# Cross attention on eight cores: low halves of the probabilities moved to GpSimd, later query lanes to SyncE, table loads behind the last keys

## The chip, the cores and the metric

The kernel runs on all 8 cores of one Trainium2 chip. Each core computes one element of the batch with the same program and exchanges nothing with the others. The metric is the device time of one launch in microseconds, which is that of the slowest core.

Engines in the text: TensorE (PE), its weight loads (PEld), VectorE (DVE), ScalarE (ACT), GpSimd (POOL), and SyncE (SP), which only issues DMAs here.

## The reference

One Perceiver layer. Per core: `x` is 128 latents x 512, the context is 2048 tokens x 512, with a key padding mask.

```
x = x + cross_attention(query = layernorm(x), key = value = context, mask)   # 16 heads of 32
x = x + segment_attention(layernorm(x))                                      # every second key
x = x + expert_layer(layernorm(x))         # gated value and output experts, then a feed-forward
```

The change touches the first line alone:

```
q = layernorm(x) @ Wq + bq;  k = ctx @ Wk + bk;  v = ctx @ Wv + bv
attn = softmax(where(mask, q k^T / sqrt(32), -inf));  out = attn v @ Wo + bo
```

## The kernel before, in words

**Precision.** Products that need more than bfloat16 are made of split operands: a high half (the value rounded to bfloat16) and a low half (what is left). For the probabilities the float32 exponential goes to `probs`, the high half to `pT_parts[0]`, and the low half is `probs - high`, written to `pT_parts[1]` by one TENSOR_TENSOR of 128 x 512. Both its inputs lie in SBUF. That subtraction is the step called `low`.

**Heads, groups, blocks.** There are H = 16 heads in G = 4 groups of HG = 4, and 2048 keys in KC = 4 blocks of 512. Keys and values are projected for one group of heads at a time. Each head needs the score maxima of its rows (`score`, a 97 x 512 product per block, L624, reduced by VectorE, L785; `peak` puts the four blocks together). The negated maximum is sent into extra lanes of the query operand (`lanes`, L629, L727). Then the scores are formed again, transposed (`turn`, four products of 128 columns, L636), ScalarE takes the exponential twice (L737 to `probs`, L739 to the high half), `low` follows, and `values` multiplies with the values (L652). `gather` divides by the sum (L819 to L821). `heads` and `out` (L706) are the output projection, one group at a time.

**Order.** `cross_order()` writes all steps in one list, and every engine walks the same list and does its own part of each item. In it, `values` of a block stands behind `turn` two blocks later, and between the heads' steps stand halves of the key and value projections of the next groups (`k_half`, `k`, `v_half`, `v`; `k_split` and `v_split` are VectorE's part of them, L809 and L813). Scores run two heads ahead of `turn`. In heads HURRY = 10 and 11 the scores of two heads are made per head turned, so that heads 12 to 15 (the late heads) have none. In the late heads the high half of block 3 is not ScalarE's: VectorE makes it with a cast of `probs` (L798) and then the low half.

**Lanes.** `score` and `turn` read their operands from `q_lanes` and `k_lanes`, where the 32 rows of a head stand three times (high and low halves). DMAs put them there: `ship` (SyncE) sends key lanes, 12 DMAs of 64 KB for each half of the keys of a group; `queries` (GpSimd) sends query lanes, 12 DMAs of 16 KB, once for heads 0 to 7 (a = 0) and once for heads 8 to 15 (a = 1, at head 3, block 1).

**SyncE.** It issues all loads in one queue. At `queries` with a = 1 it loads Wo over Wq and then the tables (`load_tables`: selection weights 512 KB, two small tables, five rows of 256 KB after broadcasting, one bias column) that later stages need. At the end of the values it loads the first four 1 MB pieces of the weight stream that segment attention starts with.

**Who makes the low half** is told by one function, and both engines wait for ScalarE's high half of that block first. ScalarE waits for `low` of the head before when it overwrites a block; TensorE waits for it ahead of `values`.

Of the kernel before, what the change touches and what calls it, by code (L numbers as in the profile page):

```python
# [17 lines left out]
H = 16  # L18
DH = D // H
HG = P // DH  # L20
G = H // HG
# [232 lines left out]
HURRY = H - HG - 2  # L254
# [2 lines left out]

def low_by(a, k):

    return "pool" if HURRY <= a < HURRY + 2 and k % 2 == 0 else "dve"  # L260


def cross_order():
# [160 lines left out]
def cross_attention(nc, x, identity, power, t, ctx_dram, mask_dram, x_dram, stream, load_tables):  # L424
# [5 lines left out]
    with ExitStack() as ctx:  # L430
        def sb(name, shape, dt=F32):
            return ctx.enter_context(nc.sbuf_tensor(f"xa_{name}", shape, dt))

        def sem(name):
            return ctx.enter_context(nc.semaphore(f"xa_{name}"))
# [4 lines left out]
        wqo = sb("wqo", [P, DC, D])  # L440
# [5 lines left out]
        q_parts = [sb(f"q_{p}", [P, 2, P], HALF) for p in ("hi", "lo")]  # L446


        q_lanes = sb("q_lanes", [P, H, P], HALF)
# [23 lines left out]
        s = Schedule(sem)  # L473
# [2 lines left out]
        w_in, w_hi, w_lo = ([sem(f"{n}{i}") for i in range(len(SPLITS))] for n in ("w_in", "w_hi", "w_lo"))  # L476
        ctx_in, ctx_hi, ctx_lo = [sem(f"ctx_in{i}") for i in range(2 * KC)], sem("ctx_hi"), sem("ctx_lo")
        wq_in, wo_in, norm_ready = sem("wq_in"), sem("wo_in"), sem("norm_ready")
        q_hi, q_lo, q_in = sem("q_hi"), sem("q_lo"), [sem(f"q_in{i}") for i in range(HG)]
        k_in = [[sem(f"k_in{half}_{i}") for i in range(HG)] for half in range(2)]  # L480
        max_ready, biased = sem("max_ready"), sem("biased")
        link_sem, prep_sem, pool_sem = sem("link"), sem("prep"), sem("pool")
# [1 line left out]
        SHIPPED = 16 * 3  # L484
# [12 lines left out]
        def part(i):  # L497

            n, a, b = SPLITS[i]
            return [y[:, a:b] for y in (raw_of[n], *weights[n])]  # L500
# [3 lines left out]

        def split_context(p, kc, half):
            return ctxT[p][:, DC // 2 * half:DC // 2 * (half + 1), kc * BLOCK:(kc + 1) * BLOCK]

        block = ctx.enter_context(nc.Block(no_gpsimd_drain=True))

        @block.sync  # L510
        def _(sp):
            def load_weight(i):
                n, a, b = SPLITS[i]
                sp.dma_start(part(i)[0], t[n][:, a:b]).then_inc(w_in[i], 16)

            def load_context(kc):
                for half in range(2):
                    sp.dma_start(staged(kc, half), ctx_dram[kc, :, DC // 2 * half:DC // 2 * (half + 1)]).then_inc(ctx_in[2 * kc + half], 16)

            load_weight(0)  # L520
            load_context(0)
            sp.dma_start(x, x_dram).then_inc(x_in, 16)
            load_context(1)
            sp.dma_start(bk_col[:], t["bk"]).then_inc(bias_in, 16)
            sp.dma_start(bq_col[:], t["bq"]).then_inc(bias_in, 16)
            load_context(2)
            load_context(3)
            load_weight(2)
            sp.dma_start(mask_words[MASK_LANE:MASK_LANE + 1, :], mask_dram).then_inc(mask_in, 16)
            sp.dma_start(wqo[:], t["wq"]).then_inc(wq_in, 16)  # L530
            load_weight(1)
            load_weight(3)
            sp.dma_start(bv_row[:], t["bv"].broadcast_to([P, D])).then_inc(row_in, 16)
            sp.dma_start(bo_row[:], t["bo"].broadcast_to([P, D])).then_inc(row_in, 16)
            for kind, a, k in s.items:
                if kind == "ship":

                    sp.wait_ge(*s.drained("k", a, 2 * k + 1))
                    keys = slice(SK // 2 * k, SK // 2 * (k + 1))
                    for i in range(HG):  # L540
                        for lanes, p in enumerate((0, 1, 0)):
                            sp.dma_start(k_lanes[lanes * DH:(lanes + 1) * DH, a % 2 * HG + i, keys], k_parts[p][i * DH:(i + 1) * DH, keys]).then_inc(k_in[k][i], 16)
                elif kind == "queries":
                    if a == 1:

                        sp.wait_ge(*s.full(kind, a, k))
                        sp.dma_start(wqo[:], t["wo"]).then_inc(wo_in, 16)
                        load_tables(sp)
                elif kind == "ahead" and a == 0:

                    sp.wait_ge(*s.full("v", G - 1, KC - 1))
                    stream.load(sp, EARLY)

        @block.gpsimd
        def _(pool):
# [12 lines left out]
            for kind, a, k in s.items:  # L568
                if kind == "norm":
                    norm.root(pool)  # L570
                elif kind == "queries":
                    pool.wait_ge(q_lo, a + 1)
                    for i in range(HG):
                        for lanes, p in enumerate((0, 0, 1)):
                            nc.gpsimd.dma_start(q_lanes[lanes * DH:(lanes + 1) * DH, 8 * a + i:8 * a + 8:HG, :], q_parts[p][i * DH:(i + 1) * DH])\  # L575
                                .then_inc(q_in[i], 16)
                    if a == 0:

                        pool.wait_ge(ctx_lo, 2 * KC)
                        nc.gpsimd.memset(v_parts[:, G // 2:G, :, :, 2 * DH:], 1.0).then_inc(ones_ready, 1)  # L580
                elif kind == "masked":
                    pool.wait_ge(mask_in, 16)

                    pool.wait_ge(norm.rstd_ready, 1)
                    nc.gpsimd.tensor_scalar(k_lanes[MASK_LANE:MASK_LANE + 1, 0, :], mask_words[MASK_LANE:MASK_LANE + 1, :].bitcast(U8),
                                            -1.0, MASKED, ALU.add, ALU.mult).then_inc(mask_ready, 1)

                    pool.wait_ge(mask_ready, 1)

                    pool.wait_ge(ctx_lo, 2 * 2)  # L590
                    for i, heads in enumerate((slice(1, HG), slice(HG, 2 * HG))):
                        n = heads.stop - heads.start
                        nc.gpsimd.dma_start(k_lanes[MASK_LANE:LANES, heads, :], k_lanes[MASK_LANE:LANES, 0:1, :].to_broadcast([LANES - MASK_LANE, n, SK]))\
                            .then_inc(lane_rows[i], 16)
                elif kind == "low":
                    if low_by(a, k) == "pool":
                        pool.wait_ge(*s.drained("turn", a, k))
                        nc.gpsimd.tensor_tensor(block_of(1, k), probs[:, k, :], block_of(0, k), ALU.subtract).then_inc(s.sem_low["pool"], 1)  # L598

        @block.tensor  # L600
        def _(pe):
# [11 lines left out]
            for item in s.items:  # L613
                kind, a, k = item
                if kind == "score":
                    out = bank(*item)
                    pe.wait_ge(q_in[a % HG], SHIPPED * (a // 8 + 1))
                    pe.wait_ge(k_in[k // 2][a % HG], SHIPPED * (a // HG + 1))
                    if k == 0 and a in (0, 1, HG):

# [90 lines left out]
        def _(act):  # L711
# [3 lines left out]
            for item in s.items:  # L715
                kind, a, k = item
# [30 lines left out]
                elif kind == "queries":  # L747
                    act.wait_ge(*s.drained(*item))
                    if a:

                        for i in range(HG):
                            act.wait_ge(q_in[i], SHIPPED)
                    nc.scalar.copy(q_parts[0][:], q_full[:]).then_inc(q_hi, 1)
                elif kind == "k":
                    act.wait_ge(*s.full(*item))
# [754 lines left out]
```

## Time and profile before

| | |
|---|---|
| median of 3 runs (lowest to highest) | 373.16 us (371.28 to 374.25) |
| profiled execution | 376.06 us, its slowest core's span 374.3 us |
| spans of the eight cores | 365.3 to 374.3 us |
| PE, DVE, ACT, POOL busy | 333.8, 265.0, 200.5, 129.4 us |
| end of cross attention on core 6 (last sum, L828) | 185.2 us |
| Wo, issue to landing | 5.0 us |
| first stream pieces, issue to landing, median | 14.0 us |

The span runs from the first to the last instruction of a core. The time of the execution is a little longer. Busy time is the share in which the engine worked; on its own it does not say what the engine is waited for. Lines are those of the kernel before. `x2` in a timeline row says that two instructions are merged in it; a bracket gives the idle time of the engine before the row and what ended it.

### The profile page before, as it was taken

How to read it: one execution, taken by the hardware profiler on the slowest of the kernel's cores; microseconds unless marked ns; L12 is line 12 of the kernel's file. 1: busy time of each engine (PE TensorE's matmuls, PEld its weight loads, DVE VectorE, ACT ScalarE, POOL GpSimd, SP SyncE). 2: the span in 40 equal slices, each digit the busy share in tenths (PEclk: the TensorE clock that was granted, in tenths of full speed). 3: DMA queues.
4: the chain of work that ended last, by engine and by line, in shares of the span. 5: the costliest groups of instructions: out<-in, count | busy, mean ns of one | idle time of the engine just before them, and what ended most of it. 6: DMA issues, size and time to landing. Idle time of an engine off the chain costs nothing.

```text
span 374.3 us, 7380 instructions; the slowest of 8 cores (365.3 to 374.3 us)
## 1 busy us (share of the span) xinstructions
PE 333.8 (89%) x2958; PEld 226.8 (61%) x2958; DVE 265.0 (71%) x446; ACT 200.5 (54%) x309; POOL 129.4 (35%) x79
## 2 busy tenths in 40 slices
PE   5679799999869999877789989999999997997993
PEld 5228746985659577755486744654555554554982
DVE  0676479979837999889513369556988999676753
ACT  2555047657626766569134424560778777574600
POOL 6034200005000002200017710880379999855001
PEclk9689899999969999969899999989999999999998
DMA  6999203419661034094099999977999999920000
GB/s 149 320 335 203 64 2 79 94 46 193 81 159 30 3 80 93 2 293 158 0 279 326 333 336 348 365 263 237 313 340 345 332 353 337 338 101 2 3 2 28
DMA packets 16644, 68.89 MB, mean 184 GB/s; under 512 B 3916, under 2 KB 4300, under 8 KB 10210
## 3 DMA queue, kind: packets, MB, share of 16 engines
q1 hardware_dynamic: 15698, 67.94, 59.1%
q0 software_dynamic: 912, 0.48, 0.6%
q8 instruction: 24, 0.39, 0.4%
q14 instruction: 10, 0.08, 0.1%
HBM read 61.37 MB, written 0.26 MB: 165 GB/s over the span
## 4 chain that ended last, share of the span: by engine, by line
PE 38%; DVE 7%; POOL 2%; issue 2%; ACT 1%; DVEq 0%
PE ma_psV L224 6%; PE sa_bank L224 4%; DVE halves L196 3%; PE ma_psY L53 2%; PE ma_quad L244 2%; PE ma_psY L55 2%; PE ma_psY L54 2%; PE ff_bank L224 2%; PE ma_psV L55 2%; PE ma_psV L54 2%; PE ma_psV L53 2%; PE ff_bank L53 1%; PE ff_bank L54 1%; PE ff_bank L55 1%; POOL halves L196 1%
## 5 line engine op out<-in xcount | busy, mean ns | idle before, releaser
L196 POOL TENSOR_TENSOR halves<-raw,halves 128x2048 bf16<-128x2048 f32 x13 | 63.4, 4892 | 32.8 <-ACT halves L184 32.8
L184 ACT CAST halves<-raw 128x2048 bf16<-128x2048 f32 x25 | 47.4, 1902 | 17.5 <-PE ma_psV L55 9.5
L737 ACT ACTIVATE xa_probs<-xa_psT 128x512 f32<-128x512 f32 x64 | 38.1, 599 | 33.9 <-PE xa_psT L636 33.2
L785 DVE TENSOR_REDUCE xa_row_max<-xa_psS 128x1 f32<-128x512 f32 x64 | 42.9, 685 | 11.5 <-PE xa_psS L624 10.8
L53 PE MATMUL xa_psP<-halves,context 128*128 128x128 bf16 x256 | 47.5, 227 | 0.0
L54 PE MATMUL xa_psP<-halves,context 128*128 128x128 bf16 x256 | 47.4, 227 | 0.0
L55 PE MATMUL xa_psP<-halves,context 128*128 128x128 bf16 x256 | 47.3, 227 | 0.0
L799 DVE TENSOR_TENSOR xa_pT<-xa_probs,xa_pT 128x512 bf16<-128x512 f32 x60 | 42.4, 709 | 0.2
L196 POOL TENSOR_TENSOR halves<-context,halves 128x2048 bf16<-128x2048 f32 x7 | 34.1, 4885 | 22.1 <-DVE ma_pT L1246 18.0
L739 ACT ACTIVATE xa_pT<-xa_psT 128x512 bf16<-128x512 f32 x60 | 35.7, 594 | 0.0
L624 PE MATMUL xa_psS<-xa_k_lanes,xa_q_lanes 97*128 97x512 bf16 x64 | 24.3, 389 | 11.6 <-DMA xa_k_lanes<-xa_k_hi 4.9
L196 DVE TENSOR_TENSOR halves<-raw,halves 128x2048 bf16<-128x2048 f32 x12 | 32.4, 2704 | 1.6 <-ACT halves L184 1.6
L53 PE MATMUL xa_psP<-context,halves 128*128 128x512 bf16 x64 | 25.6, 399 | 8.0 <-DVE context L779 8.0
L652 PEld LDWEIGHTS xa_psO<-xa_v_parts,xa_pT 128*128 128x128 bf16 x512 | 22.1, 99 | 13.9 <-DVE xa_pT L799 3.9
L652 PE MATMUL xa_psO<-xa_v_parts,xa_pT 128*128 128x65 bf16 (+1 forms) x512 | 25.4, 189 | 4.5 <-DVE xa_pT L799 3.6
L598 POOL TENSOR_TENSOR xa_pT<-xa_probs,xa_pT 128x512 bf16<-128x512 f32 x4 | 5.3, 1332 | 64.8 <-ACT xa_pT L739 64.8
L575 POOL DMA_DIRECT2D xa_q_lanes<-xa_q_hi x16 | 8.5, 537 | 53.1 <-DVE xa_q_lo L805 53.1
L54 PEld LDWEIGHTS xa_psP<-halves,context 128*128 128x128 bf16 x256 | 26.2, 102 | 1.0
L53 PEld LDWEIGHTS xa_psP<-halves,context 128*128 128x128 bf16 x256 | 26.2, 102 | 0.2
L55 PEld LDWEIGHTS xa_psP<-halves,context 128*128 128x128 bf16 x256 | 26.2, 102 | 0.0
L636 PE MATMUL xa_psT<-xa_q_lanes,xa_k_lanes 99*128 99x128 bf16 x256 | 26.1, 226 | 0.0
L53 PE MATMUL ma_psY<-halves,ma_gatedT 128*128 128x512 bf16 x64 | 24.3, 380 | 1.9 <-DVE ma_gatedT L1284 1.9
(238 smaller groups left out, 780.3 us busy)
## 6 DMA issues: line engine op xcount, KB each, us to landing
raw<-in_stream SPq DMA_DIRECT2D x32, 1024.0 KB, 14.2
context<-in_stream SPq DMA_DIRECT2D x16, 1024.0 KB, 14.0
xa_k_lanes<-xa_k_hi SPq DMA_DIRECT2D x64, 64.0 KB, 2.4
xa_k_lanes<-in_ctx SPq DMA_DIRECT2D x4, 512.0 KB, 10.0
xa_v_parts<-in_ctx SPq DMA_DIRECT2D x4, 512.0 KB, 13.2
xa_k_lanes<-xa_k_lo SPq DMA_DIRECT2D x32, 64.0 KB, 2.4
xa_wqo<-in_xattn_wq SPq DMA_DIRECT2D x1, 1024.0 KB, 15.4
xa_wqo<-in_xattn_wo SPq DMA_DIRECT2D x1, 1024.0 KB, 5.0
```

The source lines that it names most:

```text
L53: nc.tensor.matmul(out, left_hi[c], right_hi[c], start=(first and c == 0), stop=False)
L54: nc.tensor.matmul(out, left_hi[c], right_lo[c], start=False, stop=False)
L55: ins = nc.tensor.matmul(out, left_lo[c], right_hi[c], start=False, stop=(last and c == n - 1))
L184: (self.nc.scalar.copy(hi, raw) if by == "act" else self.nc.gpsimd.tensor_scalar(hi, raw, 1.0, None, ALU.mult)).then_inc(self.high_done, 1)
L196: engine.tensor_tensor(lo, self.raw[i % self.slots], hi, ALU.subtract).then_inc(self.low_done[by], 1)
L224: ins = nc.tensor.matmul(out, left[c], right[c], start=(first and c == 0), stop=(last and c == len(left) - 1))
L636: ins = nc.tensor.matmul(out[:, i * P:(i + 1) * P], k_lanes[0:LANES, a % (2 * HG), kt * P:(kt + 1) * P], q_lanes[0:LANES, a, :], start=Tru ...
L652: ins = nc.tensor.matmul(to, left, right, start=(first and m == 0), stop=(last and m == 1))
L737: ins = nc.scalar.activation(probs[:, k, :], src, ACT.Exp, scale=DH ** -0.5)
L739: ins = nc.scalar.activation(block_of(0, k), src, ACT.Exp, scale=DH ** -0.5)
L785: nc.vector.tensor_reduce(row_max[:, a % 2, k:k + 1], src, AX.X, ALU.max).then_inc(s.sem_drained["S", "dve"], 1)
L799: nc.vector.tensor_tensor(block_of(1, k), probs[:, k, :], block_of(0, k), ALU.subtract).then_inc(s.sem_low["dve"], 1)
```

## The change

1. Low halves: for heads 0 to 11 all four blocks are GpSimd's; for heads 12 to 15 blocks 0 and 2 are GpSimd's and blocks 1 and 3 VectorE's, except that block 2 of head 15 is VectorE's. Before, GpSimd had blocks 0 and 2 of heads 10 and 11 and VectorE had the other 60.
2. The query lanes for heads 8 to 15 are issued by SyncE. They have semaphores of their own.
3. Wo and the tables are loaded by SyncE behind the last key lanes (group 3, second half) instead of at `queries`.

```diff
 def low_by(a, k):
-    return "pool" if HURRY <= a < HURRY + 2 and k % 2 == 0 else "dve"
+    return "dve" if a >= H - HG and k % 2 or (a, k) == (H - 1, 2) else "pool"
...
-        q_hi, q_lo, q_in = sem("q_hi"), sem("q_lo"), [sem(f"q_in{i}") for i in range(HG)]
+        q_hi, q_lo, q_in = sem("q_hi"), sem("q_lo"), [[sem(f"q_in{a}_{i}") for i in range(HG)] for a in range(2)]
...
+        def ship_queries(queue, a):
+            for i in range(HG):
+                for lanes, p in enumerate((0, 0, 1)):
+                    queue.dma_start(q_lanes[lanes * DH:(lanes + 1) * DH, 8 * a + i:8 * a + 8:HG, :], q_parts[p][i * DH:(i + 1) * DH]).then_inc(q_in[a][i], 16)
...
+                    if (a, k) == (G - 1, 1):
+                        sp.wait_ge(*s.full("queries", 1, 0))
+                        sp.dma_start(wqo[:], t["wo"]).then_inc(wo_in, 16)
+                        load_tables(sp)
                 elif kind == "queries":
                     if a == 1:
-                        sp.wait_ge(*s.full(kind, a, k))
-                        sp.dma_start(wqo[:], t["wo"]).then_inc(wo_in, 16)
-                        load_tables(sp)
+                        sp.wait_ge(q_lo, a + 1)
+                        ship_queries(nc.sync, a)
...
                 elif kind == "queries":
-                    pool.wait_ge(q_lo, a + 1)
-                    for i in range(HG):
-                        for lanes, p in enumerate((0, 0, 1)):
-                            nc.gpsimd.dma_start(...).then_inc(q_in[i], 16)
                     if a == 0:
+                        pool.wait_ge(q_lo, a + 1)
+                        ship_queries(nc.gpsimd, a)
...
-                    pe.wait_ge(q_in[a % HG], SHIPPED * (a // 8 + 1))
+                    pe.wait_ge(q_in[a // 8][a % HG], SHIPPED)
```

## Rows read from the trace of the kernel before

**Rows 1.** View of cores: span and mean granted clock.
```profile
core 5: 369.2 us, clock 0.952
core 6: 374.3 us, clock 0.951
core 7: 372.0 us, clock 0.960
```

**Rows 2.** Stretches, core 6: length, busy (instructions) of PE, PEld, DVE, ACT, POOL, clock, DMA.
```profile
76.00:100.00 24.00, 24.00 (x289) 16.95 (x287) 20.73 (x45) 16.50 (x33) 6.31 (x12) 1.00 0.64 111
```

**Rows 3.** View of waits, TensorE of core 6: us in total, times, longest.
```profile
PE xa_psS L624 <- DVE xa_row_max L785: 3.4, 3, 1.9
```

**Rows 4.** Timeline, TensorE of core 6: start, length, what.
```profile
106.52 0.58 PE L624 MATMUL xa_psS<-xa_k_lanes,xa_q_lanes 97*128 97x512 bf16 x1 [4.88 <-DMA xa_k_lanes<-xa_k_hi]
```

**Rows 5.** Timeline, SyncE's issues on core 6.
```profile
81.70 0.34 SPq L547 DMA_DIRECT2D xa_wqo<-in_xattn_wo  x1
...
91.64 0.78 SPq L542 DMA_DIRECT2D xa_k_lanes<-xa_k_hi  x1
...
95.28 4.56 SPq L542 DMA_DIRECT2D xa_k_lanes<-xa_k_hi  x2
...
147.12 0.59 SPq L542 DMA_DIRECT2D xa_k_lanes<-xa_k_hi  x1
156.80 3.24 SPq L172 DMA_DIRECT2D context<-in_stream  x4
```

**Rows 6.** DMA issues of core 6 from 91 to 99, then 60 to 75: median to landing.
```profile
xa_k_lanes<-xa_k_hi SPq DMA_DIRECT2D x3, 64.0 KB, 11.1
...
xa_k_lanes<-xa_k_hi SPq DMA_DIRECT2D x13, 64.0 KB, 2.0
```

**Rows 7.** Timeline, SyncE's issue of Wo on core 5, then core 7.
```profile
83.51 0.34 SPq L547 DMA_DIRECT2D xa_wqo<-in_xattn_wo  x1
...
82.78 0.34 SPq L547 DMA_DIRECT2D xa_wqo<-in_xattn_wo  x1
```

**Rows 8.** Timeline, GpSimd of core 6 (three rows), then of cores 5 and 7.
```profile
83.32 1.06 POOL L575 DMA_DIRECT2D xa_q_lanes<-xa_q_hi  x2 [43.07 <-DVE xa_q_lo L805]
...
143.17 1.50 POOL L598 TENSOR_TENSOR xa_pT<-xa_probs,xa_pT 128x512 bf16<-128x512 f32 x1 [53.54 <-ACT xa_pT L739]
...
158.63 1.15 POOL L598 TENSOR_TENSOR xa_pT<-xa_probs,xa_pT 128x512 bf16<-128x512 f32 x1 [3.24 <-ACT xa_pT L739]
...
137.48 1.50 POOL L598 TENSOR_TENSOR xa_pT<-xa_probs,xa_pT 128x512 bf16<-128x512 f32 x1 [46.03 <-ACT xa_pT L739]
...
141.09 1.50 POOL L598 TENSOR_TENSOR xa_pT<-xa_probs,xa_pT 128x512 bf16<-128x512 f32 x1 [50.38 <-ACT xa_pT L739]
```

**Rows 9.** Timeline, TensorE of core 6, heads 10 to 13.
```profile
150.29 0.39 PE L624 MATMUL xa_psS<-xa_k_lanes,xa_q_lanes 97*128 97x512 bf16 x1 [1.28 <-DVE xa_row_max L785]
...
160.99 0.61 PE L624 MATMUL xa_psS<-xa_k_lanes,xa_q_lanes 97*128 97x512 bf16 x1 [1.90 <-DVE xa_row_max L785]
...
164.31 2.02 PE L706 MATMUL xa_psP<-xa_wqo,xa_oT 128*128 128x512 f32 x2
...
169.49 1.08 PE L706 MATMUL xa_psP<-xa_wqo,xa_oT 128*128 128x512 f32 x2
...
172.89 0.40 PE L652 MATMUL xa_psO<-xa_v_parts,xa_pT 128*128 128x65 bf16 x8 [0.67 <-DVE xa_pT L799]
```

**Rows 10.** Timeline, VectorE of core 6.
```profile
158.88 1.46 DVE L799 TENSOR_TENSOR xa_pT<-xa_probs,xa_pT 128x512 bf16<-128x512 f32 x1
...
171.68 0.43 DVE L798 CAST xa_pT<-xa_probs 128x512 bf16<-128x512 f32 x1
```

**Rows 11.** Timeline, ScalarE of core 6, late heads.
```profile
170.19 0.64 ACT L739 ACTIVATE xa_pT<-xa_psT 128x512 bf16<-128x512 f32 x1
...
171.06 1.10 ACT L737 ACTIVATE xa_probs<-xa_psT 128x512 f32<-128x512 f32 x2 [0.23 <-PE xa_psT L636]
...
174.91 0.60 ACT L737 ACTIVATE xa_probs<-xa_psT 128x512 f32<-128x512 f32 x1 [0.27 <-PE xa_psT L636]
```

More of the change, by code:

```diff
@@ L571, in _ @@
                 elif kind == "queries":
-                    pool.wait_ge(q_lo, a + 1)
-                    for i in range(HG):
-                        for lanes, p in enumerate((0, 0, 1)):
-                            nc.gpsimd.dma_start(q_lanes[lanes * DH:(lanes + 1) * DH, 8 * a + i:8 * a + 8:HG, :], q_parts[p][i * DH:(i + 1) * DH])\
-                                .then_inc(q_in[i], 16)
                     if a == 0:
+                        pool.wait_ge(q_lo, a + 1)
+                        ship_queries(nc.gpsimd, a)
                         pool.wait_ge(ctx_lo, 2 * KC)
@@ L751, in _ @@
                         for i in range(HG):
-                            act.wait_ge(q_in[i], SHIPPED)
+                            act.wait_ge(q_in[0][i], SHIPPED)
                     nc.scalar.copy(q_parts[0][:], q_full[:]).then_inc(q_hi, 1)
```

## The prediction, made before the change was timed

> **What bounds the kernel now.** I began with the view of cores: the time is that of the slowest core, and the cores differ. Core 6 sets it with 374.3 us, core 7 has 372.0, core 5 has 369.2 [rows 1]. The profiled execution took 376.06 us, 1.76 more than its span and 2.9 more than the median of the runs. So the first question is what cores 6 and 7 do that core 5 does not.
>
> Then the stretches: from 76 to 100 us, in the middle heads, TensorE is busy 24.00 of 24 us at full clock, VectorE 20.73 [rows 2]. Work taken from VectorE buys nothing there. The view of waits gives TensorE 3.4 us in three pieces on the row maxima of VectorE [rows 3], the same on every core. The timeline gives one larger wait, 4.88 us on a DMA of key lanes, from 101.6 to 106.5 [rows 4]; core 7 has a smaller one there and core 5 none.
>
> SyncE's queue explains it [rows 5]. The load of Wo is issued at 81.70 and nine table loads follow. The key lanes of group 2 are next: issues begin at 91.64 and then crawl, two of them taking 4.56 us from 95.28. The lanes of that stretch land 11.1 us after their issue in the median, against 2.0 us in an earlier stretch with nothing else in flight [rows 6]. They stand behind the tables.
>
> What this costs is more than the wait, because the clock falls behind it (the 512-column product takes 0.58 us in rows 4 where it takes 0.39 in rows 9). From the issue of Wo to the first low half on GpSimd (head 10, block 0) core 5 needs 137.48 - 83.51 = 53.97 us, core 7 141.09 - 82.78 = 58.31, core 6 143.17 - 81.70 = 61.47 [rows 5, 7, 8]: the tables cost core 7 4.3 us and core 6 7.5. From that low half to the end of the span core 5 takes 231.7, core 6 231.1, core 7 230.9. So what is won or lost ahead of the end of cross attention passes on whole.
>
> **Tables behind the last keys.** The change takes ten loads of some 2.8 MB from in front of group 2's keys. Core 6 would then end at 374.3 - 7.5 = 366.8, core 7 at 372.0 - 4.3 = 367.7, and core 5, which never had the wait, becomes the slowest at 369.2: -5.1 us for the slowest. Where the loads go: the last key lane is issued at 147.12, the next item on SyncE is the first four stream pieces at 156.80 [rows 5]. Wo is first used at 164.31 [rows 9], 17 us after, and landed 5.0 us after its issue (table); with heads some 4 us shorter the cover holds. The tables were through when lanes issued at 91.64 landed, about 103, so 21 us after their first issue; behind the keys that is 169, and the four pieces (14 us, table) trail to 183 at worst. Segment attention begins behind 185.2 (table), then about 181.5, and wants the first piece at once, the others one product later each. The first is in by about 173. I cost it at nothing, bounds 0 and +2.
>
> **Query lanes by SyncE.** Twelve small DMAs leave GpSimd, where two took 1.06 us from 83.32 [rows 8], and come onto SyncE, whose quiet issues take 0.59 us [rows 5] and a gap of 0.04: 7.6 us, from about 83.1 to 90.7. The next key ship begins at 91.64 on VectorE's word, so it is just not delayed; its first lanes land at 91.64 + 3 x 0.63 + 2.0 = 95.5, 6 us ahead of need. Cost nothing; the upper bound is rival (d). Behind the added wait for the low half of the queries SyncE has only that same key ship.
>
> **Low halves on GpSimd, heads 0 to 11.** GpSimd takes 1.15 to 1.50 us for one [rows 8]; VectorE under 0.78 (its cast ends at 172.11, TensorE reads the result at 172.89 [rows 9, 10]), say 0.65. From head 3, block 1 to head 10, block 0 are 27 blocks in core 5's 53.97 us: 2.0 us a block, which GpSimd keeps up with. By the order TensorE reads a low half two blocks and a projection half after it issued the scores, some 5.5 us; both exponentials and 1.5 us of GpSimd take about 3.4. Two us are left. No gain, no loss.
>
> In heads 10 and 11 VectorE sets the pace: it reduces two heads of scores for each head turned. It loses two low halves a head there. One took 1.46 us: it began at 158.88, beside a GpSimd one (158.63, 1.15 us), and ended 0.56 us behind it [rows 8, 10]. These two exclude each other, and that goes too. VectorE is freed of 1.46 + 0.65 = 2.1 us a head. TensorE's three waits are 1.28 (at 150.29), 0.2 and 1.90 us (at 160.99) [rows 9]. The first two go. The reduction that the third waits for comes about 1.4 us earlier, which leaves 0.5. Gain 2.9 us, bounds 2.0 (what remains turns into a wait of another engine) and 3.4.
>
> Behind the 1.90 us the clock was at its lower level, 1.2 GHz: the output products at 164.31 took 2.02 us, those at 169.49 took 1.08 at 2.4 GHz [rows 9], and ScalarE waited for the turned scores behind them. With 0.94 there and 0.3 on the steps that open the stretch, a clock that stays is worth 1.2 us. The product that follows the 1.28 us wait still took 0.39 us, and only 0.5 us of the 1.90 remains, so I count the gain; bounds 0 and 1.3.
>
> **Late heads, alternating.** From head 12 on, head to head takes 174.91 - 171.06 = 3.85 us [rows 11], and I follow what closes that circle: ScalarE's block 3 ends at about 171.66, VectorE casts it (171.68, 0.43 us), forms its low half, TensorE multiplies with it at 172.89 [rows 9, 10], and behind that stand the turned scores of the next block 3, which ScalarE takes at 174.91 after 0.27 us idle [rows 11]. Blocks 1 and 3 stay on VectorE, so taking 0 and 2 off shortens nothing in this circle. But GpSimd starts block 2 when its exponential ends, 170.83, and holds until 172.0; if the cast has to wait for it, it starts 0.3 us late. Once the circle is d longer, block 3 comes d later against block 2, so d = 0.3 - d, 0.16 us; with 1.50 us on GpSimd instead of 1.15, 0.33. Over three to four heads 0.5 to 1.3; I take 0.8, since rows 10 show a wait between the two engines, with bounds 0 (a cast does not wait; no row has one beside GpSimd) and +5.2 (rival b).
>
> The Trainium skill, page "SBUF — State Buffer", section "Who interferes with whom", says that a VectorE cast in its two-port mode, and a VectorE operation with two SBUF inputs, contend with GpSimd for one exclusive port pair, and that issue order decides who blocks. By that rule the loss of 0.8 us is real, without it it would be 0; its second half agrees with the 1.46 us row.
>
> **The sum**, on the slowest core: 376.06 - 5.1 - 2.9 - 1.2 + 0.8 = 367.7; I say 367.6. With the tables' wait alone gone the profile would give 371.0. The lowest of the runs before is 371.28 and their median 373.16, so some wait is in those too, and I do not take the 2.9 us off again.
>
> **Rivals.**
> (a) Only the tables' wait goes: TensorE, ScalarE or the clock keep what VectorE gives back in heads 10 and 11. 371.0 less up to 1: 370 to 371. For it: those heads have little slack on any engine. Against: the waits name the row maxima. Chance 0.17.
> (b) The late heads give it back: GpSimd takes block 0 just ahead of VectorE's low half of block 3, so that this waits as well as the cast: 0.16 + 1.15 us in each of four heads, 5.2 us: 367.6 - 0.8 + 5.2 = 372.0. It needs the exponential of block 0 to end (about 172.6) before the cast is through (172.11, or 172.4 when delayed); it misses by 0.2 us. Chance 0.10.
> (c) The key wait has another cause than the tables and stays; the rest works: 376.06 - 3.3 = 372.8. Chance 0.06.
> (d) Slower: SyncE's twelve query issues run at the pace of the crawl (4.56 us for two, 2.3 each [rows 5]). They end at 83.1 + 27 = 110, the keys land at 114, and every core waits 12 us at 101.6 and loses clock. Core 5 ends near 369.2 + 1.76 + 13 - 3.3 = 380.7. It decides from 1.2 us an issue ((97.1 - 83.1) / 12). Against it: nothing else is in the ring then. Chance 0.05.
>
> **How the numbers follow.** The forecast has 0.62; its bounds give it 364 to 369.5. One per cent is 3.7 us, about what a measurement of this kernel can tell from no change: faster is under 369.4, slower over 376.9. Faster: the forecast and a share of (a), 0.68. Same: the rest of (a), (b) and (c), 0.26. Slower: (d) and little else, 0.06. The range takes the forecast, (a) and (b): 364.0 to 372.2.
>
> **What the profile will show.** Right: no wait for key lanes at 101 us on any core, key lanes landing in 2 to 3 us, TensorE's wait for row maxima under 1 us, 1.0 to 1.5 us per GpSimd low half, 4.0 to 4.2 us per late head. Wrong: a key wait that stays, TensorE waiting for GpSimd in the middle heads, late heads of 5 us, or segment attention waiting for its first stream piece.

## The result, and the profile after

The changed kernel takes 370.3 us in the median (lowest 367.56) against 373.23 us for the kernel before (lowest 370.68), 16 runs of each. The ratio is 0.990, 95% interval 0.9873 to 0.9926: faster by 1.0%, 3.7 us, with 2.8 to 4.7 us as the interval. Some executions, of the kernel before as of the changed one, are slow at a lower granted clock on some cores; the medians here and below hold them, the ratios leave them out.

The forecast was 367.6 and the range 364.0 to 372.2. The time lies in the range, and the gain is smaller than forecast: by the forecast's own base, 376.06 us, it would have been 8.4 us, against the median before 5.6 us. By the forecast's own borders (faster is under 369.4) 370.3 us counts as "same", which had 0.26.

The profiled execution of the changed kernel took 371.61 us. The first view is that of cores: each core's span and mean granted clock. No core stands out any more as core 6 did in [rows 1].

```profile
core 5: 366.1 us, clock 0.965
core 6: 366.5 us, clock 0.965
core 7: 369.8 us, clock 0.966
```

To compare executions I cut each core's span at marks that both kernels have: the first maximum of scores, the second sum of the queries (L802 before, L808 after), the sum of the output bias (L824, L830), and the last sum of cross attention. For the slowest core of each:

| stretch | before, core 6 | after, core 7 | all cores before | all cores after |
|---|---|---|---|---|
| start to first score maximum | 40.0 | 45.7 | 38.6 to 41.1 | 41.7 to 45.7 |
| to the second query sum | 41.7 | 42.7 | 40.1 to 42.7 | 41.3 to 42.8 |
| to the bias sum (here the change acts) | 83.7 | 72.8 | 75.9 to 76.7, core 7 80.5, core 6 83.7 | 72.8 to 73.0 |
| to the last sum (late heads) | 19.1 | 19.3 | 18.7 to 19.3 | 19.2 to 20.2 |
| to the end | 189.8 | 189.3 | 189.7 to 191.8 | 188.3 to 189.3 |

The third stretch, called the middle stretch below, shows three things. Cores 6 and 7 lost 4 to 8 us in it. The other six needed 76. In the changed kernel all eight need 73. The first stretch goes the other way: this execution started 5.7 us later on its slowest core, which no part of the change touches. It comes up again at the end.

The stretches of core 7: length, busy time (instructions) of TensorE, its weight loads, VectorE, ScalarE, GpSimd, granted clock, DMA share, GB/s. The first answers [rows 2]: VectorE is down from 20.73 to 14.40 of 24 us, and TensorE was full before and is full now.

```profile
72.00:96.00 24.00, 24.00 (x360) 19.82 (x358) 14.40 (x34) 15.94 (x31) 12.79 (x12) 1.00 0.19 43
...
155.00:160.00 5.00, 3.04 (x53) 2.23 (x53) 4.19 (x13) 3.99 (x9) 2.76 (x4) 1.00 0.96 145
160.00:165.00 5.00, 3.67 (x56) 2.53 (x54) 3.81 (x9) 4.57 (x12) 3.31 (x3) 1.00 0.96 179
...
170.00:175.00 5.00, 3.24 (x66) 2.45 (x63) 3.36 (x9) 4.32 (x9) 2.50 (x2) 0.90 0.98 401
175.00:180.00 5.00, 4.19 (x25) 2.61 (x24) 1.78 (x5) 0.27 (x1) 0.00 (x0) 0.50 0.29 123
```

In the kernel before, core 7, the clock was at 0.52 where the output projection of the first twelve heads ran:

```profile
155.00:160.00 5.00, 2.72 (x33) 1.75 (x32) 4.83 (x9) 2.75 (x6) 1.15 (x1) 0.80 0.89 316
160.00:165.00 5.00, 4.80 (x49) 3.23 (x48) 4.41 (x12) 3.41 (x7) 0.00 (x0) 0.52 1.01 328
```

The waits of TensorE on core 7 of the changed kernel, from 30 to 188 us (total, times, longest). There is no wait for key lanes. The row maxima cost 1.6 us in four waits, against 4.0 us in four in the same window before. One of the four, 0.57 us in the first heads, is the same in both; the three of [rows 3] went from 3.4 to 1.0 us. GpSimd's low halves are a new row, and all three of its waits lie in the late heads.

```profile
PE xa_psS L630 <- DMA xa_q_lanes<-xa_q_lo: 5.8, 1, 5.8
...
PE xa_psO L658 <- POOL xa_pT L604: 2.1, 3, 0.9
...
PE xa_psS L630 <- DVE xa_row_max L791: 1.6, 4, 0.6
```

SyncE's issues on core 7 answer [rows 5]. The query lanes begin at 89.79 and end at 97.80. The next key lanes begin 0.58 us behind them, and Wo and the tables come behind the last key lane, from 146.87.

```profile
89.79 1.31 SPq L511 DMA_DIRECT2D xa_q_lanes<-xa_q_hi  x2
...
97.21 0.59 SPq L511 DMA_DIRECT2D xa_q_lanes<-xa_q_lo  x1
98.38 0.55 SPq L547 DMA_DIRECT2D xa_k_lanes<-xa_k_hi  x1
...
146.87 1.04 SPq L551 DMA_DIRECT2D xa_wqo<-in_xattn_wo  x1
...
157.26 7.96 SPq L172 DMA_DIRECT2D context<-in_stream  x4
```

The DMA issues of core 7 from 89 to 120 us (count, KB, median us to landing) answer [rows 6]: 2.0 where it was 11.1.

```profile
xa_k_lanes<-xa_k_hi SPq DMA_DIRECT2D x16, 64.0 KB, 2.0
...
xa_q_lanes<-xa_q_hi SPq DMA_DIRECT2D x8, 16.0 KB, 1.8
```

TensorE in the heads of the change, core 7, answers [rows 9]. The waits for row maxima, 1.28 and 1.90 us before, are 0.30 and 0.52. The first output product takes 1.08 us where it took 2.02; the last one, at 178.39, stands at the lower clock, 1.2 GHz.

```profile
148.07 0.39 PE L630 MATMUL xa_psS<-xa_k_lanes,xa_q_lanes 97*128 97x512 bf16 x1 [0.30 <-DVE xa_row_max L791]
...
157.56 0.39 PE L630 MATMUL xa_psS<-xa_k_lanes,xa_q_lanes 97*128 97x512 bf16 x1 [0.52 <-DVE xa_row_max L791]
...
160.02 1.08 PE L712 MATMUL xa_psP<-xa_wqo,xa_oT 128*128 128x512 f32 x2
...
164.73 1.08 PE L712 MATMUL xa_psP<-xa_wqo,xa_oT 128*128 128x512 f32 x2
167.30 0.39 PE L658 MATMUL xa_psO<-xa_v_parts,xa_pT 128*128 128x65 bf16 x8 [0.58 <-POOL xa_pT L604]
...
168.77 1.08 PE L712 MATMUL xa_psP<-xa_wqo,xa_oT 128*128 128x512 f32 x2
...
178.39 2.08 PE L712 MATMUL xa_psP<-xa_wqo,xa_oT 128*128 128x512 f32 x2
```

GpSimd on core 7, one low half of the middle heads and three of the late heads. In the middle it works 1.16 us and rests 0.8, block after block, and TensorE never waits for it there.

```profile
93.98 1.16 POOL L604 TENSOR_TENSOR xa_pT<-xa_probs,xa_pT 128x512 bf16<-128x512 f32 x1 [0.81 <-ACT xa_pT L745]
...
163.61 1.54 POOL L604 TENSOR_TENSOR xa_pT<-xa_probs,xa_pT 128x512 bf16<-128x512 f32 x1 [0.48 <-ACT xa_pT L745]
...
167.94 1.32 POOL L604 TENSOR_TENSOR xa_pT<-xa_probs,xa_pT 128x512 bf16<-128x512 f32 x1 [0.70 <-ACT xa_pT L745]
```

VectorE in the late heads, core 7, answers [rows 10]. The cast of block 3, 0.43 us before, takes 0.99 and 0.60 beside GpSimd, and 0.43 again in head 15, where GpSimd has nothing. The other way round, the low half that VectorE began at 163.45 took its 0.69 us, and GpSimd, begun at 163.61, took 1.54 instead of 1.16.

```profile
162.42 0.99 DVE L804 CAST xa_pT<-xa_probs 128x512 bf16<-128x512 f32 x1 [0.48 <-ACT xa_probs L743]
163.45 0.69 DVE L805 TENSOR_TENSOR xa_pT<-xa_probs,xa_pT 128x512 bf16<-128x512 f32 x1
...
166.92 0.60 DVE L804 CAST xa_pT<-xa_probs 128x512 bf16<-128x512 f32 x1 [0.88 <-ACT xa_probs L743]
...
175.00 0.43 DVE L804 CAST xa_pT<-xa_probs 128x512 bf16<-128x512 f32 x1 [0.17 <-ACT xa_probs L743]
```

ScalarE's first exponentials of two successive late heads, core 7, answer [rows 11]: 4.04 us from head to head where it was 3.85.

```profile
166.29 1.08 ACT L743 ACTIVATE xa_probs<-xa_psT 128x512 f32<-128x512 f32 x2 [0.28 <-PE xa_psT L642]
...
170.33 1.09 ACT L743 ACTIVATE xa_probs<-xa_psT 128x512 f32<-128x512 f32 x2 [0.27 <-PE xa_psT L642]
```

### The profile page after: what moved, and what is told of

The parts are those of the page before. It is cut to its first block, busy times and chain, and to the rows that moved or that the text cites. A ratio compares the mean times of both kernels' runs of the same rounds, so it can differ in the third digit from the quotient of the medians.

```text
span 369.8 us, 7380 instructions; the slowest of 8 cores (363.6 to 369.8 us)
## 1 busy us (share of the span) xinstructions
PE 329.1 (89%) x2958; PEld 223.8 (61%) x2958; DVE 237.2 (64%) x395; ACT 200.4 (54%) x309; POOL 182.2 (49%) x118
## 4 chain that ended last, share of the span: by engine, by line
PE 38%; DVE 7%; POOL 2%; issue 2%; ACT 1%; DVEq 0%
PE ma_psV L224 6%; PE sa_bank L224 4%; DVE halves L196 3%; PE ma_psY L53 2%; PE ma_psY L54 2%; PE ma_psY L55 2%; PE ma_quad L244 2%; PE ff_bank L224 2%; PE ma_psV L54 2%; PE ma_psV L55 2%; PE ma_psV L53 2%; PE ff_bank L53 1%; PE ff_bank L55 1%; PE ff_bank L54 1%; POOL halves L196 1%
## 5 line engine op out<-in xcount | busy, mean ns | idle before, releaser
L604 POOL TENSOR_TENSOR xa_pT<-xa_probs,xa_pT 128x512 bf16<-128x512 f32 x55 | 64.4, 1170 | 66.4 <-ACT xa_pT L745 66.4
L53 PE MATMUL xa_psP<-halves,context 128*128 128x128 bf16 x256 | 46.6, 225 | 0.0
L55 PE MATMUL xa_psP<-halves,context 128*128 128x128 bf16 x256 | 46.5, 225 | 0.0
L54 PE MATMUL xa_psP<-halves,context 128*128 128x128 bf16 x256 | 46.5, 225 | 0.0
L53 PE MATMUL xa_psP<-context,halves 128*128 128x512 bf16 x64 | 25.0, 391 | 9.2 <-DVE context L785 9.2
L54 PEld LDWEIGHTS xa_psP<-halves,context 128*128 128x128 bf16 x256 | 25.9, 101 | 1.1 <-issue 0.3
L53 PEld LDWEIGHTS xa_psP<-halves,context 128*128 128x128 bf16 x256 | 25.9, 101 | 0.4 <-issue 0.2
L55 PEld LDWEIGHTS xa_psP<-halves,context 128*128 128x128 bf16 x256 | 25.8, 101 | 0.0
L54 PE MATMUL xa_psP<-context,halves 128*128 128x512 bf16 x64 | 25.0, 390 | 0.0
L55 PE MATMUL xa_psP<-context,halves 128*128 128x512 bf16 x64 | 25.0, 390 | 0.0
L642 PE MATMUL xa_psT<-xa_q_lanes,xa_k_lanes 99*128 99x128 bf16 x256 | 24.8, 219 | 0.0
```

The costliest lines, as they stand in the source:

```text
L53: nc.tensor.matmul(out, left_hi[c], right_hi[c], start=(first and c == 0), stop=False)
L54: nc.tensor.matmul(out, left_hi[c], right_lo[c], start=False, stop=False)
L55: ins = nc.tensor.matmul(out, left_lo[c], right_hi[c], start=False, stop=(last and c == n - 1))
L642: ins = nc.tensor.matmul(out[:, i * P:(i + 1) * P], k_lanes[0:LANES, a % (2 * HG), kt * P:(kt + 1) * P], q_lanes[0:LANES, a, :], start=Tru ...
```

## The experiments

The first question was why the time fell by less than the slowest core lost. Two theories stood against each other, T and K in the expectations. T: typical executions of the kernel before have no key wait to speak of, the 376.06 us one was an exception, and the gain is that of the low halves. K: the key wait is in most executions, and its removal carries a part of the gain. Twelve kernels ran, two of them unchanged ones. Each ratio is against the kernel before on the same chip, with its 95% interval.

| kernel | ratio | median, before | middle stretch, eight cores |
|---|---|---|---|
| 1 tables alone | 0.9994 (0.9959 to 1.0028) | 371.87, 372.60 | 75.8 to 76.0 |
| 2 tables and query lanes | 1.0021 (0.9987 to 1.0055) | 373.68, 372.60 | 75.7 to 76.0 |
| 3 low halves alone | 1.0106 (1.0053 to 1.0159) | 376.13, 372.60 | 80.1 to 80.7 |
| 4 the changed kernel again | 0.9918 (0.9879 to 0.9958) | 370.68, 372.60 | 72.8 to 73.0 |
| 5 the kernel before again | 0.9982 (0.9944 to 1.0020) | 372.35, 373.02 | 75.7 to 76.1, core 2 77.2 |
| 6 changed, tables ahead of query lanes | 1.0129 (1.0087 to 1.0171) | 377.27, 373.02 | 77.2 to 82.7 |
| 7 changed, late heads all VectorE | 0.9893 (0.9848 to 0.9939) | 369.07, 373.02 | 73.0 |
| 8 moves, GpSimd in heads 10 and 11 only | 0.9870 (0.9839 to 0.9902) | 368.47, 373.02 | 72.9 to 73.0 |
| 9 before, GpSimd has all of heads 10 and 11 | 0.9884 (0.9853 to 0.9916) | 368.22, 372.71 | 72.9 to 73.8 |
| 10 changed, heads 10 to 15 as before | 0.9996 (0.9968 to 1.0024) | 372.35, 372.71 | 75.5 to 75.7 |
| 11 changed, query lanes on GpSimd | 1.0115 (1.0077 to 1.0153) | 377.09, 372.71 | 80.1 to 81.3 |
| 12 kernel 8, bias row loaded late | 0.9860 (0.9820 to 0.9901) | 368.07, 372.71 | 72.9 to 73.0 |

**1. The tables alone.** The kernel before with this:

```diff
+                    if (a, k) == (G - 1, 1):
+                        sp.wait_ge(*s.full("queries", 1, 0))
+                        sp.dma_start(wqo[:], t["wo"]).then_inc(wo_in, 16)
+                        load_tables(sp)
                 elif kind == "queries":
-                    if a == 1:
-                        sp.wait_ge(*s.full(kind, a, k))
-                        sp.dma_start(wqo[:], t["wo"]).then_inc(wo_in, 16)
-                        load_tables(sp)
```

> The kernel before with one edit: Wo and the tables are loaded behind the last key lanes; low halves and query lanes as before. Theory T (the tables' wait is the chance part of the kernel before, the low halves the steady part): no wait for key lanes near 101 us on any core; from VectorE's second query sum to its bias sum in head 12 every core takes 76.0 to 76.5 us, as the undisturbed cores of before did; time 0.993 to 1.000 of before (0 to 2.5 us). Rival K (the tables carry the whole gain of the change): ratio 0.988 to 0.992. Rival S (moving the tables slows the start of the kernel): first scores 3 us later than in before (at 42 to 45 us instead of 38.6 to 41.1).

The ratio is 0.9994. No core has a key wait, the middle stretch is 76 us on all, and the time stays: the move alone is worth at most 0.4% (1.5 us), and nothing by the best value.

**2. Both moves.** The changed kernel with `low_by` as before.

```diff
-    return "dve" if a >= H - HG and k % 2 or (a, k) == (H - 1, 2) else "pool"
+    return "pool" if HURRY <= a < HURRY + 2 and k % 2 == 0 else "dve"
```

> The changed kernel with the low halves as before (GpSimd only blocks 0 and 2 of heads 10 and 11): tables and query lanes moved. Theory T: as the tables alone within 0.3%: the query lanes' engine is free of cost; ratio 0.993 to 1.000; 76.0 to 76.5 us from the second query sum to head 12's bias sum. Rival Q (SyncE's query issues delay key lanes): a wait for key lanes near 101 or 105 us and 1% or more over the tables alone.

1.0021: SyncE's twelve more issues cost nothing that shows, and the moves together bring nothing.

**3. The low halves alone.** The kernel before with the changed `low_by`.

> The kernel before with the changed division of the low halves alone. Theory T: 72.8 to 73.0 us from the second query sum to head 12's bias sum on cores without a key wait (3.2 less than before), the key wait near 101 us still on some cores of some executions, late heads 0.5 us longer; ratio 0.991 to 0.997. Rival K: ratio 0.998 or more, the gain comes only with the tables' move. Rival S2 (GpSimd's new instructions delay the start): first scores 3 us later than in before.

Slower, 1.0106, which neither theory had. GpSimd on core 1 shows why: it stops at the queries, waits for VectorE, issues twelve DMAs, and then works off three low halves in one go.

```profile
79.69 1.16 POOL L598 TENSOR_TENSOR xa_pT<-xa_probs,xa_pT 128x512 bf16<-128x512 f32 x1 [0.85 <-ACT xa_pT L739]
85.63 1.09 POOL L575 DMA_DIRECT2D xa_q_lanes<-xa_q_hi  x2 [4.79 <-DVE xa_q_lo L805]
...
91.43 0.54 POOL L575 DMA_DIRECT2D xa_q_lanes<-xa_q_lo  x1
91.98 3.38 POOL L598 TENSOR_TENSOR xa_pT<-xa_probs,xa_pT 128x512 bf16<-128x512 f32 x3
```

TensorE on the same core waits for the first of them, once:

```profile
93.20 0.51 PE L652 MATMUL xa_psO<-xa_v_parts,xa_pT 128*128 128x65 bf16 x8 [5.52 <-POOL xa_pT L598]
```

**4 and 5. The changed kernel and the kernel before again**, without an edit.

> The changed kernel unchanged, for a second profile beside the others on the same chip. Theory T: ratio 0.987 to 0.993. If the later start of its first profile (first scores at 41.7 to 45.7 us against 38.6 to 41.1) was chance, this profile has them anywhere from 38 to 46 and the parts' profiles too; rival S (the change makes the start late): at 42 or later again, and earlier in the parts that lack the cause.

> The kernel before unchanged, for a second profile. Theory T: the wait for key lanes near 101 us is rare or short in most executions (since moving the tables alone gave 0.9994 of before), so most cores show under 1 us of it, and the slowest core's lateness lies in its first scores (38 to 45 us). Rival W (the wait is there in most executions and moving the tables cost the same elsewhere): two or more cores with 2.5 us or more again.

0.9918 repeats the result. The first scores of kernel 4 come at 39.8 to 45.1 us, "anywhere from 38 to 46". The kernel before, against itself, gives 0.9982 with 1 inside. Its profile has a key wait on one core of eight, a short one, as T asked; T's other half holds too, since that core has the latest first scores of the eight (42.2 us).

```profile
PE xa_psS L624 <- DMA xa_k_lanes<-xa_k_hi: 1.2, 2, 0.8
```

**6. The tables ahead again, low halves and query lanes changed.** SyncE loads Wo and the tables at `queries`, and then sends the query lanes.

```diff
                 elif kind == "queries":
                     if a == 1:
+                        sp.wait_ge(*s.full(kind, a, k))
+                        sp.dma_start(wqo[:], t["wo"]).then_inc(wo_in, 16)
+                        load_tables(sp)
                         sp.wait_ge(q_lo, a + 1)
                         ship_queries(nc.sync, a)
```

> The changed kernel with Wo and the tables back at their old place on SyncE, now ahead of the query lanes that SyncE issues. Theory T (the move matters because SyncE now has lanes of the queries and of group 2 behind the tables): a wait for query or key lanes of 2 to 8 us on most cores near 101 us and a ratio of 1.00 to 1.02 to before, 1 to 3% over the changed kernel. Rival I (the place of the tables is of no account): 0.988 to 0.994, as the changed kernel.

1.0129, and a wait for key lanes on every core, 2.2 to 7.4 us in total. SyncE on core 5: from Wo at 86.88 to the first key lane at 105.44 are 18.6 us, and the first two query issues crawl (3.60 us).

```profile
86.88 0.34 SPq L552 DMA_DIRECT2D xa_wqo<-in_xattn_wo  x1
...
95.25 3.60 SPq L511 DMA_DIRECT2D xa_q_lanes<-xa_q_hi  x2
...
105.44 0.58 SPq L547 DMA_DIRECT2D xa_k_lanes<-xa_k_hi  x1
```

**7. Late heads all VectorE.** The changed kernel with this:

```diff
-    return "dve" if a >= H - HG and k % 2 or (a, k) == (H - 1, 2) else "pool"
+    return "dve" if a >= H - HG else "pool"
```

> The changed kernel with all low halves of heads 12 to 15 on VectorE. Theory T: the cast no longer waits for GpSimd (0.43 us each), a late head takes 3.85 us instead of 4.04, 0.6 us less from head 12's bias sum to the end of cross attention (19.1 against 19.4 to 19.7); ratio 0.986 to 0.992 to before. Rival V (VectorE needs the relief there): late heads of 4.0 us or more and the row maxima's successor waits longer; ratio 0.993 or more.

0.9893. The cast is 0.43 us in each head, and ScalarE on core 6 goes from head to head in 3.86 us:

```profile
165.70 1.20 ACT L743 ACTIVATE xa_probs<-xa_psT 128x512 f32<-128x512 f32 x2
...
169.56 1.11 ACT L743 ACTIVATE xa_probs<-xa_psT 128x512 f32<-128x512 f32 x2 [0.21 <-PE xa_psT L642]
```

The four output projections are marks for the late heads. Here is core 5, whose clock stayed as on core 7 above:

```profile
158.89 1.08 PE L712 MATMUL xa_psP<-xa_wqo,xa_oT 128*128 128x512 f32 x2
163.23 1.08 PE L712 MATMUL xa_psP<-xa_wqo,xa_oT 128*128 128x512 f32 x2
167.09 1.08 PE L712 MATMUL xa_psP<-xa_wqo,xa_oT 128*128 128x512 f32 x2
...
176.43 2.07 PE L712 MATMUL xa_psP<-xa_wqo,xa_oT 128*128 128x512 f32 x2
```

The steps are 4.34, 3.86 and 9.34 us; with the alternation they are 4.71, 4.04 and 9.62. On these two cores the alternation costs 0.37 + 0.18 + 0.28 = 0.8 us. The first two steps are the same within 0.05 us on every core whose clock stayed (6 of 8 here, 12 of 16 in the changed kernel's two profiles). The third differs from core to core, 9.3 to 11.4 us here and 9.4 to 10.4 there, so of the 0.8 us only 0.55 is firm. The ratio cannot be told from the changed kernel's.

**8. The moves, and GpSimd in heads 10 and 11 alone.** As kernel 2, but all four blocks.

```diff
-    return "dve" if a >= H - HG and k % 2 or (a, k) == (H - 1, 2) else "pool"
+    return "pool" if HURRY <= a < HURRY + 2 else "dve"
```

> The changed kernel with GpSimd making the low halves of heads 10 and 11 alone (all four blocks of each). Theory T: heads 0 to 9 are bound by TensorE and give nothing, so 72.8 to 73.0 us from the second query sum to head 12's bias sum, as in the changed kernel, and late heads of 3.85 us; ratio 0.986 to 0.992. Rival E (VectorE's relief in heads 0 to 9 carries part of the gain): 73.5 to 76 us there, ratio 0.993 or more.

0.9870, and 72.9 to 73.0 us as expected: eight low halves on GpSimd instead of 55, and nothing of the gain is lost.

**9. The same line in the kernel before**, without the moves.

```diff
-    return "pool" if HURRY <= a < HURRY + 2 and k % 2 == 0 else "dve"
+    return "pool" if HURRY <= a < HURRY + 2 else "dve"
```

> The kernel before with one line changed: GpSimd forms all four low halves of heads 10 and 11 and no other; tables and query lanes stay where they were. The theory that the gain is the relief of VectorE in heads 10 and 11, and that the moves only clear the way for low halves in the early heads, wants second query sum to bias sum at 72.9 to 73.2 us (75.7 to 76.0 in the kernel before without a key wait), row-max waits of 1.3 to 1.6 us, and a ratio of 0.987 to 0.992. The theory that the moves carry a part of the gain wants 74 us or more and a ratio of 0.994 or above. A key wait may show on one core, as in the kernel before.

0.9884, and the middle stretch is 73 us on seven cores and 73.8 on core 5, which has a key wait of 0.4 us. TensorE's waits for row maxima are 1.3 us, as expected. Four low halves that change hands give the whole gain. GpSimd on core 6 is at its DMAs from 87.86 to 94.20 here too, but has no low half before 140.16.

```profile
PE xa_psS L624 <- DVE xa_row_max L785: 1.3, 3, 0.6
```

```profile
140.16 1.51 POOL L598 TENSOR_TENSOR xa_pT<-xa_probs,xa_pT 128x512 bf16<-128x512 f32 x1 [45.96 <-ACT xa_pT L739]
```

**10. The early low halves and the moves, heads 10 to 15 as before.** `low_by` returns "pool" for a < HURRY, and for blocks 0 and 2 of heads 10 and 11.

> The changed kernel, but in heads 10 and 11 GpSimd forms only blocks 0 and 2 and in heads 12 to 15 none, as before; it keeps all low halves of heads 0 to 9 and both moves. If those forty low halves are worth nothing, second query sum to bias sum is 75.7 to 76.1 us and the ratio 0.998 to 1.003. If they carry a part of the gain, it is under 75.2 and the ratio under 0.996.

0.9996, 75.5 to 75.7 us, and row-max waits of 4.0 us as before:

```profile
PE xa_psS L630 <- DVE xa_row_max L791: 4.0, 4, 1.9
```

Against the 75.7 to 76.0 us of kernel 2, which differs in these forty low halves alone, they are worth at most 0.3 us in the stretch, and nothing that the ratio shows.

**11. The query lanes back on GpSimd**, all else changed.

```diff
                 elif kind == "queries":
-                    if a == 0:
-                        pool.wait_ge(q_lo, a + 1)
-                        ship_queries(nc.gpsimd, a)
+                    pool.wait_ge(q_lo, a + 1)
+                    ship_queries(nc.gpsimd, a)
```

> The changed kernel with one thing undone: the second query lanes are issued by GpSimd again, the tables stay behind the last keys. If what the low halves alone lost was the twelve issues on GpSimd (6.3 us during which its low halves wait and TensorE behind them), second query sum to bias sum is 79 to 81 us on all cores, TensorE has one wait of 4 to 6 us for a low half at about 93 us, and the ratio is 1.008 to 1.015. If what was lost there was the tables in front of the keys, it is 73 us and the ratio 0.99.

1.0115 and 80.1 to 81.3 us. TensorE on core 4 waits 6.9 us for low halves, 5.5 of them at once. With the tables out of the way this is kernel 3 over again, so what made that slower is GpSimd's stop at the queries: the wait ahead of the twelve issues (4.8 us in kernel 3) and the issues (6.3 us). No run parts the two.

```profile
PE xa_psO L657 <- POOL xa_pT L603: 6.9, 3, 5.5
```

**12. Kernel 8 with the output bias row loaded beside the tables** instead of at the start, on a semaphore of its own.

> GpSimd's low halves in heads 10 and 11 alone, both moves kept, and the broadcast row of the output bias loaded with the tables behind the last keys and no longer at the start. If the wait of the first scores for their query lanes (2 to 7 us) comes of what is loaded at the start, the first row maximum comes 0.5 to 1.5 us earlier and the ratio is 0.983 to 0.986. If it does not, the ratio is 0.987, that of the same kernel without this edit.

Inconclusive. The first score maximum came at 37.5 to 41.9 us, but the kernel before has it at 38.6 to 42.2, and kernel 8, the same without this edit, at 38.9 to 46.2. The ratio, 0.9860, cannot be told from 0.9870.

## Why the prediction was right in its range and off in its size

**The tables' wait, forecast -5.1, was mis-sized: in the median it is worth 1.5 us at most, and nothing by the best value.** The mechanism was right. The tables in front of the keys make a key wait. Kernel 6 gives it to every core when more stands in front, and none of the nine profiles with the tables behind the keys has one in the middle stretch. What failed is the step from one execution to the median: "The lowest of the runs before is 371.28 and their median 373.16, so some wait is in those too, and I do not take the 2.9 us off again." Kernels 1 and 5 say otherwise. Without the tables in front the time is the same (0.9994), and a second profile of the kernel before has 1.2 us of key wait on one core. At 370.0 us of span that core was its slowest by 1.4, so a short wait can still cost an execution about 1 us. The profiled 376.06 us was a high one among the runs, and the 4.9 us wait with the lower clock behind it, 7.7 us in the middle stretch, was what made it so. Six of its eight cores had that stretch at 76 us, and that number was to be had before the change. Had I set the term to zero and the sum against the median, it would read 373.2 - 2.9 - 1.2 + 0.8 = 369.9, against 370.3 measured.

The two errors partly cancel. The base was 2.9 us too high and the term 5.1 too large, so the forecast came out 2.2 us too low by this step, most of the 2.7 that it missed by. The time is in the range, but by luck in part: it lies above the forecast's own bounds (364 to 369.5), in the strip that the range owes to rivals (a) and (b), and neither of them is what happened. Nor do the bounds of the terms give 364 to 369.5: all at their best they give 367.7 - 0.5 - 0.1 - 0.8 = 366.3, all at their worst without (b) 367.7 + 2.0 + 0.9 + 1.2 = 371.8.

**Low halves in heads 10 and 11, forecast -2.9: right in its place, a little less.** The three waits for row maxima went from 3.4 to 1.0 us, -2.4. The third is 0.52 as forecast. The first was to vanish and is 0.30. The second, 0.20, was to vanish and is still there. Kernel 9 shows that the low halves of these two heads give the whole gain, with what they spare the clock; kernel 10 shows that the early ones and the moves give none.

**The clock, forecast -1.2: right on most cores.** In both profiles of the kernel before, all 16 cores ran the first output product at the lower clock, 1.2 GHz (2.02 us). In both profiles of the changed kernel 12 of 16 ran it at 2.4 GHz (1.08 us), and 4 still at the lower. On core 7 the step from the third waited score to that product is 160.02 - 157.56 = 2.46 us, against 162.23 - 158.91 = 3.32 before:

```profile
158.91 0.61 PE L624 MATMUL xa_psS<-xa_k_lanes,xa_q_lanes 97*128 97x512 bf16 x1 [1.90 <-DVE xa_row_max L785]
162.23 2.02 PE L706 MATMUL xa_psP<-xa_wqo,xa_oT 128*128 128x512 f32 x2
```

From the first to the second output product a core whose clock stays takes 4.34 us in kernel 7, against 5.19 on most cores before. The two together would be 1.7 us, somewhat more than forecast. Only this fall went. A second one, at the end of cross attention, was there before and stays: the last output product takes 1.8 to 2.1 us in the changed kernel and took 1.6 to 2.1 before.

**Late heads, forecast +0.8: right, with 0.55 to 0.8** by the marks of kernel 7, and 4.04 us a head lies in the 4.0 to 4.2 forecast. The cast does wait for GpSimd: 0.60 and 0.62 us in heads 13 and 14, the forecast 0.16 us later. In head 12 it is 0.99, because there GpSimd begins block 2 at 161.97, ahead of the cast at 162.42 by 0.45 us, so more of it is left. The Trainium skill, page "SBUF — State Buffer", section "Who interferes with whom", has whichever instruction is issued first hold the shared ports for its whole length. The trace agrees in both directions (cast 0.99 behind GpSimd, GpSimd 1.54 behind VectorE), but for a small overlap. In four pairs of core 7 and in the 1.46 us pair of [rows 10], the second instruction took its time alone plus what was left of the first, less 0.13 to 0.15 us.

**Low halves in heads 0 to 9, forecast 0: right** (kernel 10). VectorE lost a third of its work there and TensorE was at 24.00 of 24 us before and after.

**Query lanes by SyncE, forecast 0: right** (kernel 2), with 8.0 us for the twelve against 7.6 forecast. I had not asked the opposite question, what they cost if they stay. With GpSimd in the chain of every block, the twelve issues and the wait ahead of them cost 7.3 us (kernels 3 and 11). So both moves are the price of the early low halves (kernel 6 for the tables), and those bring nothing. Tables at their old place with SyncE's query lanes ahead of them were not run. The Trainium skill, page "DMA: Bandwidth & Descriptors", section "Issuing engines are not separate DMA queues", calls the time to initiate a DMA usually small relative to the DMA. For these small ones it is not small: an issue takes 0.53 us on GpSimd, and a 16 KB transfer of the changed kernel lands in 1.8 us. The issues also come one after another, so that the twelve hold GpSimd for 6.3 us.

**Where the loads go, forecast 0: right.** Wo is issued 13.2 us ahead of its first use on core 7 and lands after 8.6 us, not 5.0, so the cover was thinner than forecast and still enough. TensorE has no wait for it, and none for a piece of the weight stream.

**The rivals.** (a), only the tables' wait goes, has the measured time in its 370 to 371 and is refuted in its mechanism: the tables' wait gave nothing, and what VectorE gave back was kept. (b) did not happen: behind each of the three casts that wait on core 7, VectorE begins its low half 0.16 to 0.38 us ahead of GpSimd's block 0 and takes its 0.69 us, and no core of the two profiles has that low half waiting. (c) is refuted, by kernel 6 and by the nine profiles without the wait. (d) needs the tables in front of the query lanes. In the changed kernel the issues run at 0.6 us, in kernel 6 two of them take 3.60.

The step that failed was the first one: 5.1 us off one execution, 2.2 us off the median, where next to nothing was to be had. The other terms, together -3.3, came out at -2.6 to -2.9 by the marks: 76.0 to 73.0 or 72.8 in the middle stretch, and +0.3 or +0.4 in the late heads, part of it the lower clock of the last product. The ratio gives -3.7, with -2.8 at the near end of its interval; what makes up the difference is not shown.

**The faster version.** Kernel 9 changes one line and reaches 0.9884, kernels 8 and 12 reach 0.987 and 0.986. These three can't be told apart, nor, by their intervals, from the changed kernel at 0.990 and 0.992. By the marks, leaving the late heads to VectorE is worth 0.55 to 0.8 us.

## What to carry to other kernels

A wait in one execution is not a wait in the median. Before a stall on some cores is put into the sum, look at what the undisturbed cores take for the same stretch, and set the sum against the median by those.

When an engine joins the chain of every block, list all that stands in its own queue. Here twelve small DMAs and the wait ahead of them, free while GpSimd was idle, cost 7 us once it had work.

Relief pays where the waits name the engine relieved: four low halves in two heads did all the good of 51.

## What the runs showed of the hardware

**The start varies by more than the change is worth.** The first scores wait for their query lanes on every core, 0.2 to 7.0 us. The first score maximum comes between 36.8 and 46.2 us over all cores and kernels, the same program included (38.6 to 42.2 in two profiles of the kernel before, 39.8 to 45.7 in two of the changed one). Kernels 1 and 9, which have the start of the kernel before, reach 43.6 and 44.8, so the later start need not come of the change; the profiles are too few to exclude it. On core 6 before and on core 7 after, the landing of the first query lanes, issued by GpSimd (count, KB, median us), was:

```profile
xa_q_lanes<-xa_q_hi POOLq DMA_DIRECT2D x8, 16.0 KB, 2.6
```

```profile
xa_q_lanes<-xa_q_hi POOLq DMA_DIRECT2D x8, 16.0 KB, 6.4
```

Core 7 was the slowest core of the changed kernel by its start, and not by anything in its middle stretch. The landing is one half of that. The other is that its first query lanes are issued at 35.52 us, the latest of the eight cores, against 33.17 on core 6 before; cores 0, 2 and 6 have longer landings (7.5 to 7.7 us) and earlier first scores. What makes issue and landing vary stays open; kernel 12, which loads one row less at the start, did not settle it.

**A wait of 5.5 us of TensorE costs more than itself.** In kernels 3 and 11 the middle stretch grows by 7.1 us or more over the changed kernel's. The products behind the wait run at the lower clock, granted 0.50 from 90 to 95 us on core 1 of kernel 3: eight with 65 columns take 0.51 us where they take 0.38.
